# Routed experts over tokens sorted by expert, rows moved by indirect transfers

### What is the reference?

```python
    def _L1_ffn_ref(hidden_states, gate_w, sh_gate, sh_up, sh_down, rt_gate, rt_up, rt_down):
        ...
        def _swiglu(x, wg, wu, wd):
            return jax.nn.silu(x @ wg) * (x @ wu) @ wd
        b, s, h = hidden_states.shape
        x = hidden_states.reshape(-1, h)
        logits = x @ gate_w
        top_val = jnp.max(logits, axis=-1, keepdims=True)
        top_id = jnp.argmax(logits, axis=-1)
        score = jax.nn.sigmoid(top_val)
        xs = x * score
        g = jnp.einsum('th,ehi->eti', xs, rt_gate)
        u = jnp.einsum('th,ehi->eti', xs, rt_up)
        act = jax.nn.silu(g) * u
        y = jnp.einsum('eti,eih->eth', act, rt_down)
        onehot = jax.nn.one_hot(top_id, E, dtype=x.dtype)
        routed = jnp.einsum('eth,te->th', y, onehot)
        shared = _swiglu(x, sh_gate, sh_up, sh_down)
        return (shared + routed).reshape(b, s, h)
    ...
    x = x + _L1_ffn_ref(_layernorm(x, axis=-1), ...)
```

### Which lines change?

The logits, the choice of the expert and the shared expert stay. New is the way from there. Each token gets a row number in a list sorted by expert, in which each expert's part begins at a multiple of 128; the number is worked out from counts by small matmuls and VectorE steps. Eight indirect transfers write the scaled token rows (128 rows of 144 elements each, the token's number in them) to a buffer in HBM that was filled with blank rows in the stage before. The buffer is read back as 15 tiles of 128 rows. Each tile belongs to one expert, whose number TensorE loads into a register that addresses the weights. A tile's gate and up are one fp32 matmul of 512 columns with the tokens on the output's partitions; the activated tile is transposed, multiplied by the down weights, and written by one of 15 further indirect transfers to the token's row in a second HBM buffer. That buffer is read back in two transfers and added to the residual and the shared expert's output, which TensorE makes as rows in PSUM. The high and low parts, the masks and the stage of its own for the output are gone.

```diff
                 for kind, name in enumerate(("gate", "up")):
-                    sp.dma_start(s.rt_raw[:, kind, :, :], i["L1_ffn_rt_" + name].rearrange("e h i -> h e i")
-                                 ).then_inc(sem("routed_loaded"), 16)
-                sp.dma_start(s.rt_down[:, :, :, :], i["L1_ffn_rt_down"].rearrange("e (j p) n -> p e j n", p=P)
+                    sp.dma_start(s.rt_in[:, :, kind * 2 * P:(kind + 1) * 2 * P],
+                                 i["L1_ffn_rt_" + name].rearrange("e h i -> h e i")).then_inc(sem("routed_loaded"), 16)
+                sp.dma_start(s.rt_down[:, :, :].rearrange("p e (j n) -> p e j n", n=P),
+                             i["L1_ffn_rt_down"].rearrange("e (j p) n -> p e j n", p=P)
                              ).then_inc(sem("routed_loaded"), 16)
+                sp.wait_ge(sem("blank_ready"), 1)
+                sp.dma_start(s.sorted_rows[:, :].rearrange("(n p) r -> p n r", p=P), s.blank[:, :, :]
+                             ).then_inc(sem("blank_stored"), 16)
+            @block.gpsimd
+            def _(pool):
+                s.pool(nc.gpsimd.memset(s.blank[:, :, :], 0.0))
+                nc.gpsimd.iota(s.blank[:, :, P:P + 1].bitcast(I32), [[P, s.SLOTS]], base=TOK, channel_multiplier=1
+                               ).then_inc(sem("blank_ready"), 1)
...
+def stage_experts(s, i, out):
...
-    SLOTS = 4
+    SLOTS = s.SLOTS
...
+                sp.wait_ge(sem("rows_scattered"), 16 * TILES)
+                for g, tiles in enumerate(GROUPS):
+                    mine = slice(tiles[0], tiles[-1] + 1)
+                    sp.dma_start(slot_rows[:, mine, :], s.sorted_rows[tiles[0] * P:(tiles[-1] + 1) * P, :].rearrange(
+                        "(n p) r -> p n r", p=P)).then_inc(sem(f"slot_rows_loaded_{g}"), 16)
+                sp.wait_ge(sem("routed_scattered"), 16 * SLOTS)
+                for b in range(BATCH):
+                    sp.dma_start(returned[:, 4 * b:4 * b + 4, :], s.token_out[b * SEQ:(b + 1) * SEQ, :].rearrange(
+                        "(n p) d -> p n d", p=P)).then_inc(sem(f"returned_{b}"), 16)
+                for b in range(BATCH):
+                    sp.wait_ge(sem("out_rows_ready"), b + 1)
+                    sp.dma_start(out[b].rearrange("(n p) d -> p n d", p=P), out_rows[:, 4 * b:4 * b + 4, :]
+                                 ).then_inc(sem("stored"), 16)
+                sp.wait_ge(sem("stored"), 32)
...
+                g.tensor_copy(earlier16[:, :], earlier[:, :]).then_inc(sem("moe_constants"), 1)
+                pool.wait_ge(sem("blank_stored"), 16)
+                for t in range(TILES):
+                    pool.wait_ge(sem("slots_ready"), 1)
+                    pool.wait_ge(sem("token_rows_ready"), t // 4 + 1)
+                    g.indirect_dma_start(s.sorted_rows[:, :], bass.IndirectOffsetOnAxis(slot_index[:, t:t + 1], 0),
+                                         token_rows[:, t, :], None).then_inc(sem("rows_scattered"), 16)
+                for n in range(SLOTS):
+                    pool.wait_ge(sem(f"slot_rows_loaded_{n // 4}"), 16)
+                    pool.wait_ge(sem("slot_out_ready"), n + 1)
+                    g.indirect_dma_start(s.token_out[:, :], bass.IndirectOffsetOnAxis(token_ids(slot_rows, n), 0),
+                                         slot_out[:, n, :], None).then_inc(sem("routed_scattered"), 16)
...
+                def slots_across(g):
+                    act.wait_ge(sem("slots_turned"), g + 1)
+                    a(slot_x[:, GROUPS[g][0]:GROUPS[g][-1] + 1, :],
+                      bank[:, 6 + g % 2, 0:len(GROUPS[g]) * P].rearrange("p (n d) -> p n d", d=P),
+                      ACT.Copy).then_inc(sem("slot_x_ready"), 1)
+                def routed_tanh(n):
+                    act.wait_ge(sem("routed_gate_up"), n + 1)
+                    act.wait_ge(sem("shared_ready"), len(UNITS))
+                    if n >= 2:
+                        act.wait_ge(sem("routed_ready"), n - 1)
+                    a(tanh[:, n % 2, 0:INNER], bank[:, n % 2, 0:INNER], ACT.Tanh, scale=0.5
+                      ).then_inc(sem("routed_tanh"), 1)
+                def inner_across(n):
+                    act.wait_ge(sem("inner_turned"), n + 1)
+                    if n >= 2:
+                        act.wait_ge(sem("routed_out"), n - 1)
+                    a(inner_t[:, n % 2, :], bank[:, 2, 0:INNER], ACT.Copy).then_inc(sem("inner_t_ready"), 1)
...
+                def rows(b):
+                    dve.wait_ge(sem("tokens_turned"), b + 1)
+                    v.tensor_tensor(token_rows[:, 4 * b:4 * b + 4, 0:P],
+                                    bank[:, 4 + b, :].rearrange("p (q d) -> p q d", d=P),
+                                    score[:, 4 * b:4 * b + 4, :].to_broadcast([P, 4, P]), ALU.mult
+                                    ).then_inc(sem("token_rows_ready"), 1)
...
+                step(v.tensor_scalar(filled[:, 0, :], bank[:, 7, TILES * EXPERTS:(TILES + 1) * EXPERTS],
+                                     1.0 / P, (P - 1.0) / (2 * P), ALU.mult, ALU.add))
+                step(v.tensor_scalar(filled[:, :, :], filled[:, :, :], ROUND, ROUND, ALU.add, ALU.subtract))
+                step(v.tensor_tensor(table[:, :, :], lower[:, :, :],
+                                     filled[:, :, :].to_broadcast([P, EXPERTS, EXPERTS]), ALU.mult))
+                step(v.tensor_reduce(start[:, 0, :], table[:, :, :], AX.X, ALU.add))
+                step(v.tensor_tensor(place[:, :, :],
+                                     bank[:, 7, 0:TILES * EXPERTS].rearrange("p (t e) -> p t e", e=EXPERTS),
+                                     start[:, :, :].to_broadcast([P, TILES, EXPERTS]), ALU.add))
+                step(v.tensor_tensor(place[:, :, :], place[:, :, :], chosen16[:, 0:TILES, :], ALU.mult))
+                step(v.tensor_reduce(slot[:, :], place[:, :, :], AX.X, ALU.add))
+                v.tensor_copy(slot_index[:, :], slot[:, :]).then_inc(sem("slots_ready"), 1)
+                rows(1)
+                step(v.scalar_tensor_tensor(end[:, :, :], filled[:, :, :], float(P), start[:, :, :],
+                                            ALU.mult, ALU.add))
+                step(v.tensor_tensor(passed[:, :, :], slot_start[0:1, :, :].to_broadcast([1, SLOTS, EXPERTS]),
+                                     end[0:1, :, :].to_broadcast([1, SLOTS, EXPERTS]), ALU.is_ge))
+                step(v.tensor_reduce(owner[:, :], passed[:, :, :], AX.X, ALU.add))
+                step(v.tensor_scalar(owner[:, :], owner[:, :], EXPERTS - 1.0, None, ALU.min))
+                v.tensor_copy(owner_index[:, :], owner[:, :]).then_inc(sem("owners_ready"), 1)
+                for n, (b, j) in enumerate(UNITS):
+                    target = shared_inner[:, j, b, :]
+                    dve.wait_ge(sem("shared_tanh"), n + 1)
+                    step(v.scalar_tensor_tensor(target, tanh[:, n % 2, :], 1.0, bank[:, 2 * (n % 2), :],
                                                 ALU.add, ALU.mult))
...
+                def routed(n):
+                    target = inner[:, n % 2, :]
+                    dve.wait_ge(sem("routed_tanh"), n + 1)
+                    if n >= 2:
+                        dve.wait_ge(sem("inner_turned"), n - 1)
+                    step(v.scalar_tensor_tensor(target, tanh[:, n % 2, 0:INNER], 1.0, bank[:, n % 2, 0:INNER],
+                                                ALU.add, ALU.mult))
+                    v.scalar_tensor_tensor(target, target, 0.5, bank[:, n % 2, INNER:], ALU.mult, ALU.mult
+                                           ).then_inc(sem("routed_ready"), 1)
+                def slot_result(n):
+                    dve.wait_ge(sem("routed_out"), n + 1)
+                    v.tensor_copy(slot_out[:, n, :], bank[:, 3, 0:P]).then_inc(sem("slot_out_ready"), 1)
+                for n in range(SLOTS + 2):
+                    if n < SLOTS:
+                        routed(n)
+                    if n >= 2:
+                        slot_result(n - 2)
+                dve.wait_ge(sem("base_ready"), 1)
+                for b in range(BATCH):
+                    dve.wait_ge(sem(f"returned_{b}"), 16)
+                    v.tensor_tensor(out_rows[:, 4 * b:4 * b + 4, :],
+                                    bank[:, 4 + b, :].rearrange("p (q d) -> p q d", d=P),
+                                    returned[:, 4 * b:4 * b + 4, :], ALU.add).then_inc(sem("out_rows_ready"), 1)
...
                 ins.then_inc(sem("routed_logits"), 1)
+                for b in range(BATCH):
+                    for q in range(4):
+                        ins = nc.tensor.transpose(bank[:, 4 + b, q * P:(q + 1) * P], xn[:, b, q * P:(q + 1) * P],
+                                                  s.identity[:, :])
+                    ins.then_inc(sem("tokens_turned"), 1)
                 def shared_unit(n):
+                    b, j = UNITS[n]
+                    if n >= 2:
+                        pe.wait_ge(sem("shared_ready"), n - 1)
```

(182 more changed lines are left out.)

164 lines of the change are left out of this document (38 added, 126 removed).

### Where does the old version spend its time?

One profiled execution on the slowest core, in us unless ns is written; L12 is line 12 of the kernel. 1 busy time (PEld: TensorE's weight loads), 2 busy tenths in 40 slices (PEclk: granted clock), 3 DMA queues, 4 the chain that ended last, 5 costly groups with the idle time before them and its releaser, 6 DMA issues. The chain is left out here.

```text
span 714.0 us, 9361 instructions
## 1 busy us (share of the span) xinstructions
PE 636.9 (89%) x3498; PEld 360.6 (51%) x3498; DVE 455.4 (64%) x823; ACT 276.4 (39%) x453; POOL 340.0 (48%) x285
## 2 busy tenths in 40 slices
PE   3658898999998999999889679989999899999997
PEld 2616443434434343444255334756777665668743
DVE  5682355687747356776358946799999534574780
ACT  2101255555554345555225427653443115620000
POOL 4400114788893068888600040019999100645880
PEclk8566799999999999999989999899999769999999
DMA  7100000000000000000000000000000005000000
GB/s 194 25 0 1 0 1 1 1 1 1 1 0 1 0 1 1 1 1 1 0 1 1 0 0 1 1 0 1 0 1 0 3 3 176 24 1 2 0 1 29
DMA packets 12515, 8.55 MB, mean 12 GB/s; under 512 B 4075, under 2 KB 11445, under 8 KB 12469
## 3 DMA queue, kind: packets, MB, share of 16 engines
q1 hardware_dynamic: 11045, 7.26, 3.7%
q10 hardware_dynamic: 1040, 0.52, 0.3%
q0 software_dynamic: 384, 0.17, 0.1%
HBM read 7.42 MB, written 0.52 MB: 11 GB/s over the span
## 5 line engine op out<-in xcount | busy, mean ns | idle before, releaser
L736 DVE TENSOR_REDUCE peaks<-bank 128x2 f32<-128x1024 f32 (+1 forms) x80 | 91.3, 1141 | 62.3 <-PE bank L867 49.7
L653 ACT ACTIVATE probs<-bank 128x1024 f32<-128x1024 f32 (+1 forms) x80 | 78.5, 1022 | 58.8 <-PE bank L907 48.8
L925 PE MATMUL bank<-probs,values 128*64 128x512 f32 (+1 forms) x320 | 78.8, 607 | 0.0
L582 POOL TENSOR_TENSOR prob_sums<-prob_sums,probs 128x1024 f32<-128x1024 f32 x32 | 75.7, 2367 | 6.4 <-ACT probs L653 5.0
L1493 POOL TENSOR_TENSOR dr_asked<-dr_state,queries 128x512 f32<-128x512 f32 x32 | 48.9, 1529 | 51.2 <-ACT dr_state L1599 51.0
L756 DVE RECIPROCAL sum_inverse<-squared 128x256 f32<-128x256 f32 x32 | 55.0, 1735 | 21.5 <-ACT squared L665 21.5
L579 POOL TENSOR_TENSOR prob_sums<-probs 128x1024 f32<-128x1024 f32 x16 | 38.0, 2376 | 58.9 <-ACT probs L653 58.9
L1599 ACT ACTIVATE dr_state<-bank 128x256 f32<-128x256 f32 x64 | 24.6, 384 | 47.5 <-DVE dr_padded L1716 39.3
L1882 PE MATMUL bank<-dr_xn,identity 128*128 128x256 f32 x128 | 41.4, 405 | 0.7 <-DVE dr_xn L1729 0.6
L1879 PE MATMUL bank<-dr_state,identity 128*128 128x256 f32 x128 | 38.9, 385 | 1.9 <-DVE queries L1699 1.0
L587 POOL TENSOR_TENSOR prob_sums<-prob_sums,probs 77x1024 f32<-77x1024 f32 x16 | 37.9, 2368 | 0.3
(11 more groups left out here) (409 smaller groups left out, 1337.4 us busy)
## 6 DMA issues: line engine op xcount, KB each, us to landing
x_wkv<-in_L_xattn_Wkv SPq DMA_DIRECT2D x2, 512.0 KB, 6.2
rt_raw<-in_L_ffn_rt_gate SPq DMA_DIRECT2D x1, 1024.0 KB, 6.2
rt_raw<-in_L_ffn_rt_up SPq DMA_DIRECT2D x1, 1024.0 KB, 8.8
x_rows<-in_x ACTq DMA_DIRECT2D x1, 512.0 KB, 3.9
x_wq<-in_L_xattn_Wq SPq DMA_DIRECT2D x1, 512.0 KB, 3.8
x_wo<-in_L_xattn_Wo SPq DMA_DIRECT2D x1, 512.0 KB, 8.4
ffn_w<-in_L_ffn_w SPq DMA_DIRECT2D x2, 256.0 KB, 5.6
out<-out_rows SPq DMA_DIRECT2D x2, 256.0 KB, 2.6
```

The costliest lines, as they stand in the source:

```text
L582: s.pool(nc.gpsimd.tensor_tensor(total, total, probs[:, side, kt, :, :], ALU.add))
L653: a(probs[0:w, n % 2, kt, :, :], bank[0:w, at:at + 2, :], ACT.Exp).then_inc(sem("probs_ready"), 1)
L736: v.tensor_reduce(target, source, AX.X, ALU.max).then_inc(sem("max_taken"), 1)
L925: ins = mm(bank[at, OUT, :], values[0:w, kt, j * P + hh * DH0:j * P + (hh + 1) * DH0], probs[0:w, n % 2, kt, hh, :], start=kt == 0, stop=k ...
```

### What were the times without the change?

| | us |
|---|---|
| median of 3 runs | 714.47 |
| the profiled execution's own time | 715.74 |
| span of the profile | 714.0 |
| TensorE busy in the span | 636.9 (89%) |
| VectorE busy | 455.4 (64%) |
| GpSimd busy | 340.0 (48%) |
| ScalarE busy | 276.4 (39%) |
| expert stage and output, from about 605 us on | 109 |

### What was predicted before the run?

TensorE was taken to bound the old expert stage, and a latency chain the new one: from chosen experts at about 618 us, its terms reach 687, plus 5 for a lower clock, giving 692 us; range 680 to 711.

### Did it help?

Run time went down by 3.8%.

The changed kernel takes 688.04 us, the median of 4 runs (681.96 to 690.04); the kernel before took 715.17 us (710.32 to 717.06) beside it. The ratio is 0.962, with a 95% interval of 0.9583 to 0.9656: faster by 27 us.

The account below looks back on a forecast made before the run.

Parts of the forecast that it names:

- start of the stage to the chosen experts: Opening of the expert stage, up to the expert choice: unchanged from before, 12.7 us, ending about 618 us.
- counting and slot arithmetic: Small steps after the experts are chosen, giving each token its row number: an estimated 4 us, to 622.
- eight scatters with the last landing: Indirect transfers issued one behind the other by GpSimd: 1.3 us per issue, 13 us with the last landing, to 635.
- rows read back and turned: Between scatters and tiles, loading rows back and transposing them: 4.5 us, to 639.5, with the shared expert's matmuls hidden below.
- 15 tiles: Expert work with two tiles in flight: 2.4 us a tile, 36 us, to 676; a low clock adds 5 in all.
- last store, read back, add, output: After the tiles: indirect store 3.5 us, reading rows back 2.5, add 1, output store 2.6.
- close: End of the kernel after the output store: 1.5 us, bringing the forecast to 687 before the clock allowance.
- first step: Kernel before, expert stage: TensorE sets its end, busy 75.74 of 76.00 us from 632 to 708 us.
- strongest counter: 23 indirect transfers each hold GpSimd 3 us or more; returns take 45 us, total about 718; slower by over 1%: 0.09.

### Why was the prediction right?

The forecast was 692 us (680 to 711) and faster; 688.04 was measured. It was a sum of terms, and they compare as follows, by the trace of the changed kernel from the start of the expert stage.

| term of the forecast, us | forecast | trace |
|---|---|---|
| start of the stage to the chosen experts | 12.7 (as before) | 15.65 |
| counting and slot arithmetic | 4 | 4.35 |
| eight scatters with the last landing | 13 | 13.2 |
| rows read back and turned | 4.5 | 9.5 |
| 15 tiles | 36, or 41 at a low clock | 31.2 |
| last store, read back, add, output | 9.6 | 10.3 |
| close; in the trace, what its span leaves out (681.96 less 680.2) | 1.5 | 1.8 |
| sum | 81.3 to 86.3 | 86.0 |

**The main cause.** The time fell because TensorE no longer runs all tokens through all 8 experts. The stretch in which it did so took 76.00 us, of which TensorE was busy 75.74, by an estimate some 71 of them for the routed experts (192 instructions 0.227 us apart and 64 of them 0.43 apart) and the rest for the shared one. The 15 tiles of 128 rows with one expert each take 31.2 us. Rows are what it saves: 8,192 pairs of token and expert before, 1,920 rows in tiles after. The other number format of the tiles saves nothing: three products of 512 columns in the reduced format took 0.68 us, where an fp32 one is two instructions 0.43 us apart. Experiments on the old kernel show that this work was the limit. With the products of four experts left out and nearly all of the masking of inputs and inner values cut to an eighth of its columns, it took 680.3 us against 714.51, 34.2 us less for 33.8 us of left-out products. With the masking cut alone it took 714.04 against 714.51. But with the products left out alone it took 699.83 against 713.65, only 13.8 us less, as TensorE then waited for masked values from VectorE and GpSimd, and its granted clock fell to 0.92 over the stage. So the forecast's first step, that TensorE sets the end of the stage, holds for the kernel as it stood; and the change could collect what it did because it removed the masks together with the products. The forecast took both away without asking how close the second limit stood.

**The chain that comes in.** In net the stage is 24.5 us shorter, not the 45 us between the 76.0 and the 31.2, because of what now stands around the tiles. The forecast had this right: the scatters at 1.3 us apiece (1.26 in the trace, 0.96 of it holding GpSimd), the last landing, the return. Its strongest counter, that an indirect transfer holds GpSimd for 3 us or more so that the 15 returns set the pace, did not come: a return held it for 0.957 us, and from the first to the last GpSimd was idle 10.9 of 24.3 us. The counter's own numbers add up to some 714 us (648, 4.5 for the rows, 45 for the returns, 11 for the end and 5 for the clock), not to the 718 it names.

**The term that was mis-sized.** "Loading the rows back and turning them: 4.5 us" took 9.5. The transfer was as quick as forecast: the first rows landed 3.0 us after their issue. What was left out is that TensorE loads 15 expert numbers into registers, one by one in its own stream, after its last product of the residual and the shared expert: 7.9 us of idle TensorE, of which some 4.6 lie behind the landing of the first rows. With the loads made twice the kernel took 699.51 us and the gap was 17.8 us; with fixed experts and no loads it took 682.08 us, the gap was 1.6 and the whole term 4.3, close to the forecast 4.5; with plain transfers in place of the scatters, which bring the rows sooner, it took 688.58 us and the gap was still 8.1. The Trainium skill, DMA: Bandwidth & Descriptors, "Latency and other measured facts", puts a tensor_load at no less than about 600 ns; of the two figures for a register load here, 0.65 us lies above that and 0.53 a little below it, if it is the same kind of load.

**The term that was too large.** The tiles were priced at 2.4 us, with a part for the lower clock. They took 31.2 us, 2.1 each with the start and the drain; in the middle one gate and up product follows the last after 1.6 to 2.0 us. The forecast looked for the latency of two tiles in flight; the trace shows TensorE busy in 28.78 of 31.20 us, at a granted clock of 0.94. The clock did fall beside the tiles (0.66 in the gap ahead of them, 0.50 in the return), where TensorE has nothing to do and it costs nothing but the first tile, whose product and the next took 3.78 us instead of about 2.

**The start of the stage.** The forecast kept the time to the chosen experts at 12.7 us, and it took 15.65 in this trace and 14.0 in each of the three traces of kernels made from the changed one, which begin in the same way. VectorE now waits 2.6 us for constants that GpSimd makes before it centers the input. TensorE then idles 1.8 us for the squares, and 16 small products that took 2.05 us before take 3.62 us at a granted clock of 0.78 over that stretch. The three other traces have the same wait of 1.8 us and a clock of 0.88, so what set the clock is not shown.

**How much was luck.** In the forecast of 692 us the tiles stand at 41, with 5 for a low clock. Against its 86.3 the trace is off by +3.0 at the start, +5.0 in the loads' term, -9.8 in the tiles and +1.5 in the rest, which makes 86.0. Errors of nearly 10 us each way cancelled; that the sum came out so close is luck. The 4 us from 692 to the measured 688.04 lie ahead of the stage, by an estimate: the forecast let the stage start at 605.3 as in the trace of before, and 688.04 less 86.0 is 602.0.

### What carries over to other kernels?

When one engine is busy without a gap, look at what would wait next before crediting its removal: here half of the products alone were worth 13.8 of 33.8 us, and products and masks together 34.2. A gap in which an engine waits for nothing that the profile shows, in a kernel that reads registers, is to be counted in loads (some 0.6 us each). One would move them to where that engine is idle, or spread them; no run here tried it. A serial chain of transfers in front of a stage costs only what sticks out behind the work that the consuming engine has left; it was worth nothing here to make the 13 us scatter shorter. With the register loads gone the landing is the next limit, and TensorE waits 1.6 us for it.

### What did the runs show of the hardware?

- A register load from SBUF, as this kernel makes it, costs TensorE's stream 0.53 us (15 loads in 8.0 us) to 0.65 us (15 more in 9.7 us), and leaves no busy instruction in the profile.
- An indirect scatter of 128 rows of 576 bytes holds GpSimd for 0.96 us, follows the last after 1.26 us, and lands in 2.3 us.
- Masking multiplies of 512 columns took VectorE a median of 693 ns when each began just ahead of GpSimd's with a pause behind it (GpSimd's then took 1.65 us), and a median of 1,634 ns when both engines ran them mostly without a pause.
- A matmul whose weights are addressed by a register is as fast as one with a fixed address, median 595 ns either way; a tile of such matmuls took some 0.06 us longer.
